# A sorted-edge graph layer on one core: one-hot masks built from a PSUM copy of the index row, three PSUM banks for the head sums, and one gathered tile moved from SyncE to ScalarE

## The diff under test

The index row (iota) is copied once into PSUM, and all one-hots read it from there. The head sums rotate over three PSUM banks and not four, and are added with a lag of two and not three. The three normalization steps of the next head batch stand one head tile earlier in the order. By the formulas of the ownership loop SP gets 14 tiles (not 15) and ACT 3 (not 2), POOL still 1018; the last tile of SP is number 999 of the 1035 and not 1007, the last of ACT stays number 1015.

```diff
-NHP = 4
-HLAG = 3
+NHP = 3
-ACT_TILES, ACT_EVERY, ACT_LATE = 2, 80, 15
-SP_EVERY, SP_FIRST, NSP = 60, 150, 3
+ACT_TILES, ACT_EVERY, ACT_LATE = 3, 55, 10
+SP_EVERY, SP_FIRST, NSP = 64, 150, 3
...
-        if b + 1 < NHB and k in (2, 4, 5):
-            head_items.append(({2: "centre", 4: "spread", 5: "factor"}[k], b + 1))
+        if b + 1 < NHB and k in (1, 3, 4):
+            head_items.append(({1: "centre", 3: "spread", 4: "factor"}[k], b + 1))
...
+        iota_ps = aps[:, 1, 0:HOH]
...
-            return (mps[:, 0, :], mps[:, 1, :], zps[:, 0, :], aps[:, 1, :])[t % NHP]
+            return (mps[:, 0, :], mps[:, 1, :], zps[:, 0, :])[t % NHP]
...
-                    e.tensor_scalar(oh[:, t % NOH, 0:w], iota[:, 0:w], rel_all[:, col:col + 1], wgt_all[:, col:col + 1],
+                    e.tensor_scalar(oh[:, t % NOH, 0:w], iota_ps[:, 0:w], rel_all[:, col:col + 1], wgt_all[:, col:col + 1],
                                     ALU.is_equal, ALU.mult).then_inc(s_oh, 1)
...
-                    e.tensor_scalar(hoh[:, t % NHOH, 0:w], iota[:, 0:w], rel_all[:, t:t + 1], wgt_all[:, t:t + 1],
+                    e.tensor_scalar(hoh[:, t % NHOH, 0:w], iota_ps[:, 0:w], rel_all[:, t:t + 1], wgt_all[:, t:t + 1],
                                     ALU.is_equal, ALU.mult).then_inc(s_hoh, 1)
...
                 e.wait_ge(s_ez, emptied[s_ez])
+                e.wait_ge(s_dup, NCH)
+                link(e.tensor_copy(iota_ps, iota[:, :]))
...
-                        while len(heads) > (0 if t + 1 in HEAD_ENDS else HLAG):
+                        while len(heads) > (0 if t + 1 in HEAD_ENDS else LAG):
```

## The program it belongs to

```python
def layer(node_feats, src, dst, etype, norm, basis, comp, bias, res_w, res_b, gamma, beta):
    N, R = node_feats.shape[0], comp.shape[0]            # 12500 nodes, 64 relations
    W = einsum('rb,bio->rio', comp, basis)               # 64 x 64 x 64
    msg = node_feats[src] * norm                         # 200000 edges
    s = segment_sum(msg, etype * N + dst, R * N).reshape(R, N, -1)
    h = relu(einsum('rni,rio->no', s, W) + bias)
    y = h + relu(node_feats @ res_w.T + res_b)
    return (y - y.mean(0)) * rsqrt(y.var(0) + 1e-5) * gamma + beta

h = relu(layernorm(x))                                   # x is 12500 x 64, f32
out = x + layer(h, src, dst, edge_type_64, edge_weight1, ...)   # dst is sorted
```

## The kernel as it stood

| | us |
|---|---|
| median of 3 runs (lowest, highest) | 2546.34 (2530.51, 2558.1) |
| time of the profiled execution | 2558.1 |
| span of the profile | 2556.0 |
| PE busy | 1688.4 |
| POOL busy | 1470.7 |
| ACT busy | 1129.1 |
| DVE busy | 888.5 |
| mean granted TensorE clock | 0.687 of full speed |

### One profiled run, no edit

The page is one execution under the profiler, slowest core; times in us unless marked ns, Lnnn a source line. Parts: engine busy times, 40 slices in busy tenths (PEclk is TensorE's granted clock), DMA queues, the critical chain, the costliest instruction groups (busy, mean ns, idle before and its releaser), DMA issues. The chain is left out here.

```text
span 2556.0 us, 29255 instructions
## 1 busy us (share of the span) xinstructions
PE 1688.4 (66%) x6571; PEld 816.1 (32%) x6571; DVE 888.5 (35%) x3174; ACT 1129.1 (44%) x3118; POOL 1470.7 (58%) x1564
## 2 busy tenths in 40 slices
PE   1266767877777777366666677778878787862223
PEld 1222323323222222244444434434434343321112
DVE  0441011112000000255555536636546373621323
ACT  0255555655555653655555535535346252500001
POOL 7264535455455554466666666666666666666662
PEclk9997879878788888555555565575665757575555
DMA  7166767777677784111111111111111121112111
GB/s 141 28 225 242 287 234 293 297 287 278 256 278 276 298 323 159 48 40 39 44 39 40 43 28 43 40 28 44 36 36 40 27 44 28 35 28 45 44 30 58
DMA packets 121115, 308.65 MB, mean 121 GB/s; under 512 B 49600, under 2 KB 49883, under 8 KB 95618
## 3 DMA queue, kind: packets, MB, share of 16 engines
q1 hardware_dynamic: 56878, 233.24, 23.4%
q0 software_dynamic: 49472, 50.76, 10.6%
q10 hardware_dynamic: 14588, 22.76, 3.2%
HBM read 80.28 MB, written 226.35 MB: 120 GB/s over the span
## 5 line engine op out<-in xcount | busy, mean ns | idle before, releaser
L581 POOL DMA_INDIRECT shared<-z_table,idx_all x1018 | 964.0, 947 | 586.0 <-issue 249.7
L553 POOL DMA_INDIRECT acc<-in_x,idx_all x520 | 493.8, 950 | 452.7 <-DMA head_rows<-acc 303.1
L1184 PE MATMUL zps<-wp,res 128*128 128x512 bf16 x2352 | 614.4, 418 | 201.2 <-issue 97.6
L618 ACT ACTIVATE zst<-zps 128x512 f32<-128x512 f32 (+1 forms) x784 | 450.0, 599 | 351.5 <-PE zps L1184 220.9
L1184 PEld LDWEIGHTS zps<-wp,res 128*128 128x128 bf16 x2352 | 229.2, 104 | 576.8 <-issue 207.5
L723 ACT ACTIVATE res<-res,hw 128x64 f32<-128x64 f32 x1056 | 357.1, 426 | 108.8 <-issue 60.9
L1317 PE MATMUL mps<-wp,res 128*128 128x160 f32 (+4 forms) x528 | 272.1, 620 | 152.4 <-issue 81.9
L1050 DVE TENSOR_SCALAR shared<-iota,rel_all,wgt_all 128x36 f32<-128x36 f32 (+9 forms) x1035 | 309.2, 327 | 137.5 <-ACT res L690 137.2
L1302 PE MATMUL zps<-shared 128*64 128x36 f32 (+9 forms) x1350 | 206.0, 317 | 139.0 <-issue 87.5
L710 ACT ACTIVATE res<-res,hm 128x64 f32<-128x64 f32 x528 | 176.0, 334 | 212.5 <-DVE hm L1081 108.6
L1302 PEld LDWEIGHTS zps<-shared 128*64 128x64 f32 x1350 | 142.1, 197 | 344.3 <-issue 284.9
(11 more groups left out here) (179 smaller groups left out, 1055.3 us busy)
## 6 DMA issues: line engine op xcount, KB each, us to landing
z_table<-zst SPq DMA_DIRECT2D x194, 1024.0 KB
wp<-z_table SPq DMA_DIRECT2D x1920, 0.2 KB
head_rows<-acc SPq DMA_DIRECT2D x66, 256.0 KB
res<-head_rows ACTq DMA_DIRECT2D x64, 256.0 KB
shared<-z_table,idx_all POOLq DMA_INDIRECT x1018
acc<-in_x,idx_all POOLq DMA_INDIRECT x520
wp<-z_table ACTq DMA_DIRECT2D x256, 0.2 KB
zst<-in_x ACTq DMA_DIRECT2D x12, 256.0 KB
```

The lines of the kernel that those rows point to most:

```text
L553: e.indirect_dma_start(out=ring[:, b % NRING, i, :], out_offset=None, in_=x, in_offset=bass.IndirectOffsetOnAxis(ap=idx_first[:, t:t + 1] ...
L581: e.indirect_dma_start(out=ys[:, q % NY, :], out_offset=None, in_=table[:, :], in_offset=bass.IndirectOffsetOnAxis(ap=idx_all[:, col:col + ...
L618: e.activation(to, frm, ACT.Copy).then_inc(s_ez, 1)
L1184: last = e.matmul(to, lhsT=stationary(px, pw), rhs=moving(px, pw), start=(a == 0), stop=(a == 2))
```

## Measured

Run time went up by 1.4%.

The changed kernel took 2577.92 us, median of 4 runs (2555.64 to 2590.45), against 2544.7 us for the kernel before in 4 runs (2530.51 to 2558.1). The ratio is 1.0135, 95% interval 1.009 to 1.018: slower by 23 to 46 us. Over all 21 executions on record of the changed kernel the median is 2584.05 us. Ratios and means here leave out slow executions, those well above their kernel's fastest, and so the ratios are not the quotients of the medians given.

A forecast was written before the change was run, and what follows sets the result against it. It took the supply of table rows as the bound: ACT's last row near 2592 plus a 28 us tail gave 2620, less 15 for earlier normalization a span near 2605, less 10 a median of 2595 us, range 2500 to 2620.

The forecast's parts named there:

- The supply of table rows paces the stage, and the one-hots don't set it: Table stage: row supply bounds it; POOL's 68 or 69 gathers per 100 us (1.46 us each) not set by one-hots or head order.
- Their end near 2512 us stays: POOL's gathers: the change keeps all 1018, so they still end near 2512 us.
- The 25 us at SP's last tile come free: Kernel's end: with one tile fewer SP ends near 2430, freeing PE's 24.9 us wait for SP's last row tile.
- ACT starts where it did: ACT's row fetches: they can start only when the head has ended, at 2284.6 us as before.
- A third tile adds about 100 us: ACT's fetches: at 0.81 us each, the third tile adds about 100 us, so its last row lands near 2592.
- 15 us back from the earlier normalization steps: Head stage: earlier steps shorten PE's waits for ACT, about 27 us in all; 15 us gained, span near 2605.
- The tail of 28 us: Kernel's end: 28 us from the last late row to the end, as before (2528 to 2556).
- The median 10 us below the profiled span: Measured median against profile: 10 us lower, so a span near 2605 gives 2595 us.
- POOL's gaps come from sharing SBUF access with DVE's one-hots: Table stage: PSUM reads remove gaps, head ends 80 to 130 us earlier, time about 2500; faster by over 1%: 0.27.

## Review

### Why the prediction held in direction, over-sized its main term and named the wrong pacemaker

The main cause of the slowdown is the row tile that moved from SP to ACT. ACT can't fetch before the head has ended, and its third tile makes its last row 26 us later (1566.0 us after the first gather; the kernel before used its last late row, SP's, at 1539.9). The new ownership alone took 2576.5 us, ratio 1.0177 (1.0098 to 1.0255); the changed kernel with the old ownership took 2549.2 us, ratio 1.0038 (1.0003 to 1.0074). By the means, against 2540.9 us before, the ownership alone costs 30 us (three executions), everything else 9 (ten), and both together 38 (17).

**The supply of table rows paces the stage, and the one-hots don't set it.** Half of this held. The prediction took the rate as fixed, from equal rates with and without head work, and the rate stayed: 674 gathers in 1000 us before, 675 after, 674 with the index row back in SBUF, and 673 with ten gather buffers fewer. But it isn't the supply that sets it. A gather's rows have been moved 2.1 us after it starts, and PE multiplies them 47 us after it starts (medians of the kernel before); POOL can start a gather every 1.25 us and its longer gaps end when PE frees a buffer. PE's order sets the pace, at about 1.48 us a gather, by something that no run here shows. With the head work spread over 56 tiles fewer the head ended 75 us earlier, 1.34 us per tile, so in this kernel the head's length goes by the tiles beside it, and far less by its own work.

**"Their end near 2512 us stays."** This step failed. The last gather starts 1539.4 us after the first, 17.6 us later than before. PE works in one fixed order, stood 42.8 us in front of ACT's second tile, and freed no gather buffer meanwhile; POOL then stood 19.1 us. The prediction counted only ACT's last tile; but the new ownership also wants ACT's second tile 48 tiles after its first, some 70 us at the gathers' pace, and ACT took 85 us to fetch it. A late tile of one fetcher stops the others once their buffers are full.

**The 25 us at SP's last tile come free.** They did: SP was through at 2423.5, and PE's last wait is one for ACT. But the three waits for ACT's tiles, 14.5, 42.8 and 24.8 us, take their place. They don't add up to the loss, since PE finds gathered tiles ready after a wait and catches up.

**ACT starts where it did.** It does: 1295.3 us after the first gather the head is added up, 1294.1 before.

**"A third tile adds about 100 us."** The mechanism is right, the size too large, and this is the term that put the forecast high. ACT took 267.5 us for 384 fetches, 60 more than the 207.8 for 256. The third tile itself took 76 us, and the second 85 where it had taken 107. The sum multiplied 128 fetches by the 0.81 us of a stretch in which POOL gathered all the time. In the trace with the new ownership alone, ACT made 29 fetches in the 25 us from 2400, while POOL made 17 gathers, and 57 in the next 25 us, in which POOL made 7; it made 59 in the 25 us from 2500, with no gather at all (0.42 us each). Late rows stop PE, full buffers stop POOL, and then the late rows come faster, so that the loss checks itself. In the changed kernel the gathers pause in the same manner between 2466 and 2485 us and have ended at 2538. That SP had finished made no such difference: ACT made 34 fetches in the 25 us before 2425, with SP fetching beside it, and 32 in the 25 us after, without.

**15 us back from the earlier normalization steps.** This was not there. Between 1100 and 2200 us, PE's waits for ACT's factors fell from 26.8 to 8.7 us, as forecast, while its waits for DVE's sums (lines 1033 and 1043) rose from 60 to 102 us; the head's length counted from the first gather is 1.2 us longer. So what PE gained at ACT's factors it lost at DVE's sums. Whether the three banks, the shorter lag or the slower one-hots make these longer was not separated.

**The tail of 28 us** measured 24.4 us. **The median 10 us below the profiled span** held: 2577.9 and 2587.9.

**The rival: POOL's gaps come from sharing SBUF access with DVE's one-hots.** It falls: the one-hots changed their cost and the gathers kept their rate, and the gaps end with PE's freeing of a buffer. A head one-hot of 160 columns went from 372 to 434 ns and one of 288 from 442 to 569 ns, that is from 0.55 to 1.05 ns a column. The Trainium skill, VectorE: DVE Perf Modes, Mode 2×_2P, says that a float32 tensor_scalar gives two results a cycle if source and destination are in SBUF and not if it reads PSUM; the two slopes agree with that. The Trainium skill, SBUF — State Buffer, Who interferes with whom, says that a DVE instruction in such a mode and GpSimd contend for the shared port pair, and that the one issued first blocks the other. By that rule the gathers could have become faster here. What the traces show of it is small: a gather's busy time went from 947 to 943 ns, and the rate by one in 674.

In sum the forecast was a median of 2595 us, measured 2577.9, and a span of 2605, and the profile shows 2587.9, both 17 less: the third tile cost 40 us less than assumed, the earlier steps gave 15 us less, ACT's start was 10 us later (9.1 of them the later first gather), and what follows ACT's last fetch took 25.5 us instead of 28. That the time came within 17 us is in part luck, as the errors have opposite signs; and slower by over 1% had been given a chance of 0.56, in a range of 120 us.

### What to carry to other kernels

When work is moved between fetchers that feed one ordered consumer, write down for each when it may start and how long it needs, and compare its last item with the end of the slowest supply: here SP had 25 us too much, and the move gave ACT 26 us beyond that. Compare also the distance in the order between two items of one fetcher with its time for one: 48 tiles here, some 70 us, against 85. A fetch price read beside another queue's transfers is an upper price: here it halved when the gathers stood, and one late tile made them stand. And an equal rate with and without some work shows that this work doesn't set the rate, but not what does. Before a stream is called supply-bound, look how long its data lie ready before they are used: 2.1 us to land and 47 us to use mean that the consumer sets the pace.

### What the runs showed of the hardware

One-row fetches through ACT's queue slow down beside gathers of POOL: 57 to 59 fetches in 25 us with few or no gathers, 29 with 17 gathers and 19 with 19, though the core's DMA engines were busy only 14 to 19% of the time in these slower stretches. PE and DVE don't explain it: in the kernel with the new ownership alone they were equally busy in the 25 us from 2400 and from 2500 (PE 1.63 us in both, DVE 4.65 and 4.42), and only the gathers differ. Windows of the gathers with the new ownership alone; the second and the fourth have few or none:

```profile
2400.00:2425.00 25.00, 15.49 (x17) 0.50 0.19 43
2425.00:2450.00 25.00, 5.30 (x7) 0.50 0.05 10
2475.00:2500.00 25.00, 17.45 (x19) 0.50 0.14 26
2500.00:2525.00 25.00, 0.00 (x0) 0.50 0.00 1
```

and ACT's fetch instructions in the same four windows (shortest, median and longest in ns, first and last start):

```profile
L407 ACTq DMA_DIRECT2D wp<-z_table x29: 2/234/701, 2401.1 to 2424.9; - x29
L407 ACTq DMA_DIRECT2D wp<-z_table x57: 2/235/468, 2424.9 to 2449.9; - x57
L407 ACTq DMA_DIRECT2D wp<-z_table x19: 7/466/712, 2476.9 to 2498.6; - x19
L407 ACTq DMA_DIRECT2D wp<-z_table x59: 2/231/466, 2500.7 to 2524.9; - x59
```

The gathers don't slow down in turn. In the kernel before, it is 2.14 us (median) from a gather's start to its last packet in the first 36, with no fetches beside them, 2.14 with SP's fetches, and 2.14 with SP's and ACT's. Their rate, 67 to 69 in 100 us before and after ACT starts, says less, as PE sets it.

Gathers aren't all that moves the price of a fetch: in the changed kernel SP made 27 fetches in the 25 us from 2200 and 49 in those from 2250, with 17 or 18 gathers in both; in the second DVE and ACT had little to do (9.9 and 0 us busy, 21.9 and 14.5 in the first). Where the fetches are held up was not tested.
